# A mixture-of-experts layer whose activations are turned by transposing DMAs in place of TensorE

**Trace summary.** How to read it: one execution, slowest core, us unless ns; L and a number is a source line. 1 busy time by engine, 2 the same in 40 slices (tenths; PEclk the granted TensorE clock), 3 DMA queues, 4 the chain that set the end, 5 groups by cost and what they waited for, 6 DMA issues and landing times.

```text
span 490.6 us, 8319 instructions
## 1 busy us (share of the span) xinstructions
PE 382.6 (78%) x2669; PEld 259.7 (53%) x2690; DVE 368.9 (75%) x818; ACT 206.3 (42%) x476; POOL 250.6 (51%) x183
## 2 busy tenths in 40 slices
PE   3999577667687854799489898749999899999970
PEld 3876354434364654355278343529566566666640
DVE  1376989999999780457353679997999999988872
ACT  1785766337531020355327023213455455555430
POOL 0049499999999104012317989990579411111210
PEclk9999779999999975999879999966999999999995
DMA  8986702221000001111186976624753211111004
GB/s 255 284 294 191 250 0 62 75 101 43 23 21 0 1 0 50 44 49 34 33 219 253 392 257 235 217 65 120 280 176 104 76 39 38 38 38 38 18 17 116
DMA packets 25138, 55.75 MB, mean 114 GB/s; under 512 B 4608, under 2 KB 13792, under 8 KB 24736
## 3 DMA queue, kind: packets, MB, share of 16 engines
q1 hardware_dynamic: 15152, 43.31, 26.6%
q10 hardware_dynamic: 7840, 7.59, 5.8%
q0 software_dynamic: 2112, 4.41, 2.7%
HBM read 49.04 MB, written 9.50 MB: 119 GB/s over the span
## 4 chain that ended last, share of the span: by engine, by line
DVE 26%; PE 15%; issue 6%; DMA 2%; ACT 1%; DVEq 0%; SPq 0%; ACTq 0%; POOL 0%; POOLq 0%
PE ps L433 14%; DVE big L1544 4%; DVE ps L1538 4%; DVE big L1534 3%; DVE big L1698 2%; DVE big L1546 2%; DVE xn L1323 2%; DVE big L1691 1%; DMA big<-by_token 1%; DMA by_token<-big,tag_to 1%; PE ps L682 1%; DVE big L1509 1%; DVE tags L1525 1%; DVE big L1679 0%; DVE big L1482 0%
## 5 line engine op out<-in xcount | busy, mean ns | idle before, releaser
L433 PE MATMUL ps<-big 128*128 (+11 forms) x1477 | 241.7, 323 | 62.7 <-DVE big L1438 23.0
L433 PEld LDWEIGHTS ps<-big 128*128 128x128 bf16 (+4 forms) x1497 | 135.2, 115 | 137.4 <-issue 44.9
L1235 POOL DMA_INDIRECT by_token<-big,tag_to x24 | 24.0, 1001 | 120.7 <-DVE big L1509 78.1
L1199 POOL TENSOR_TENSOR big<-big 128x1536 bf16<-128x1536 f32 (+3 forms) x34 | 71.3, 2097 | 22.4 <-DMA big<-in_ex 13.2
L1438 DVE TENSOR_TENSOR_SCAN big<-big,ps 128x576 f32<-128x576 f32 x48 | 64.9, 1352 | 4.6 <-ACT big L1000 0.4
L1265 POOL TENSOR_TENSOR big<-big 128x1152 f32<-128x1152 f32 x23 | 60.3, 2622 | 1.8 <-DVE big L1438 0.4
L433 PE MATMUL ps<-big,ident 128*128 128x288 f32 x192 | 57.6, 428 | 1.2 <-DVE big L1468 1.2
L1000 ACT ACTIVATE big<-big,negA 128x280 f32<-128x280 f32 x96 | 42.3, 518 | 29.5 <-DVE big L1438 27.6
L1087 ACT ACTIVATE ps<-ps 128x256 f32<-128x256 f32 x63 | 23.2, 368 | 63.9 <-PE ps L433 55.6
L1056 ACT ACTIVATE big<-ps 128x512 bf16<-128x512 bf16 x79 | 47.1, 596 | 5.5 <-PE ps L682 5.4
L1208 POOL TENSOR_TENSOR big<-land 64x768 bf16<-64x768 f32 (+1 forms) x34 | 42.9, 1263 | 2.8
(11 more groups left out here) (167 smaller groups left out, 427.0 us busy)
## 6 DMA issues: line engine op xcount, KB each, us to landing
big<-in_ex SPq DMA_DIRECT2D x9, 768.0 KB, 4.9
land<-in_ex SPq DMA_DIRECT2D x18, 384.0 KB, 3.8
big<-in_ex SPq DMA_DIRECT2D x9, 576.0 KB, 5.9
big<-in_ex SPq DMA_DIRECT2D x8, 512.0 KB, 4.7
land<-in_ex SPq DMA_DIRECT2D x16, 256.0 KB, 2.8
big<-in_ex SPq DMA_DIRECT2D x8, 384.0 KB, 5.7
sorted<-in_blank SPq DMA_DIRECT2D x1, 2709.0 KB, 12.9
big<-sorted ACTq DMA_DIRECT2D x19, 129.0 KB
```

What stands on the lines that cost most here:

```text
L433: return nc.tensor.matmul(o_, l, r, start=start, stop=stop)
L1199: link(PV.tensor_tensor(wpair[L][:, e, lo:hi, 0], wf32[L][:, e, lo:hi], wpair[L][:, e, lo:hi, 1], ALU.subtract))
```

**Timings so far.**

| | before |
|---|---|
| median of 3 runs | 494.27 us (493.99 to 494.77) |
| profiled execution | 492.53 us |
| its span | 490.6 us |
| mean granted TensorE clock | 0.927 |
| TensorE busy | 382.6 us, 78% |
| TensorE weight loads | 259.7 us, 53% |
| VectorE busy | 368.9 us, 75% |
| ScalarE busy | 206.3 us, 42% |
| GpSimd busy | 250.6 us, 51% |

**Reference program.**

```python
def _expert(xf, W1, W2, W3):            # W1, W3: 192 x 768, W2: 768 x 192
    gate = jnp.minimum(xf @ W1, LIMIT)
    up = jnp.clip(xf @ W3, -LIMIT, LIMIT)
    return jax.nn.silu(gate) * up @ W2

scores = jnp.sqrt(jax.nn.softplus(flat @ gate_w))
_, indices = jax.lax.top_k(scores + gate_bias, 2)
weights = jnp.take_along_axis(scores, indices, axis=1)
weights = weights / jnp.clip(weights.sum(axis=-1, keepdims=True), 1e-06)
y = _expert(flat, w1s, w2s, w3s)        # the shared expert
...
return (y + routed).reshape(B, T, D)    # routed: weighted sum of the two chosen experts
```

**Patch.** In the second expert layer a transposing DMA, issued by SyncE, moves `hb` to `hT`. TensorE's transposes of it and ScalarE's copies are gone. `hb` and `hT` become rings of three, chosen by the chunk number within the tile (in the room of an unused tile `hf` and of the rings of two), and the down matmuls run four chunks behind gate and up, not three. VectorE waits for the transfer of chunk q-3 before it writes `hb` again, and SyncE waits for the down matmuls of chunk q-3 before it writes `hT` again.

Since SyncE is now taken by this, it issues all loads of the second layer's experts ahead of it, without the earlier wait for two tiles; the landing loads of the last two experts are issued by GpSimd, just before it splits them. Some semaphores are merged. The first expert layer stays as it was.

```diff
+RING = 3
+LAG_DOWN = 4
@@ class Tiles
-            def __init__(self, at, top):
+            def __init__(self, at, top, ring):
...
-                self.hf = carve(2 * CHUNK).rearrange("p (r c) -> p r c", r=2)
-                self.hb = carve(2 * CHUNK).bitcast(BF16).rearrange("p (r w c) -> p r w c", r=2, w=2)
-                self.hT = carve(2 * CHUNK).bitcast(BF16).rearrange("p (r k m) -> p r k m", r=2, k=4)
+                self.hb = carve(ring * CHUNK).bitcast(BF16).rearrange("p (r w c) -> p r w c", r=ring, w=2)
+                self.hT = carve(ring * CHUNK).bitcast(BF16).rearrange("p (r k m) -> p r k m", r=ring, k=4)
@@ SyncE
-            load_experts(1, range(early, LATE))
-            sp.wait_ge(sem("tx_mm1"), 2)
-            load_experts(1, range(LATE, L1.experts))
-
-            for k in range(2):
-                sp.wait_ge(sem(f"od_{k}"), 16 * ((L1.first + 1 - k) // 2))
-            sp.dma_start(shared, made_d[0:T].rearrange("(n p) c -> p n c", p=TP)).then_inc(sem("ld_shared"), 16)
+            for e in range(early, L1.experts):
+                load_whole(1, e)
+            for e in range(early, LATE):
+                load_landing(1, e)
+
+            def turn_h(q):
+                r = q % RING
+                sp.wait_ge(sem("h_split1"), q + 1)
+                if q >= RING:
+                    sp.wait_ge(sem("dn_mm1"), q - RING + 1)
+                sp.dma_start_transpose(tl[1].hT[:, r], tl[1].hb[:, r].rearrange("p w c -> p (w c)")).then_inc(
+                    sem(f"hT_made_{r}"), 16)
+
+            for q in range(L1.chunks * L1.tiles):
+                turn_h(q)
+                if q == L1.chunks * (L1.first + 5):
+                    for k in range(2):
+                        sp.wait_ge(sem(f"od_{k}"), 16 * ((L1.first + 1 - k) // 2))
+                    sp.dma_start(shared, made_d[0:T].rearrange("(n p) c -> p n c", p=TP)).then_inc(sem("ld_shared"), 16)
@@ TensorE, down
-                    ge(pe, sem(f"hT_done{L}"), q + 1)
+                    if L == 1:
+                        pe.wait_ge(sem(f"hT_made_{c}"), 16 * n + 16)
+                        r = c
+                    else:
+                        ge(pe, sem(f"hT_done{L}"), q + 1)
...
+                    if L == 1:
+                        last.then_inc(sem("dn_mm1"), 1)
@@ TensorE, step
-                        if not isinstance(n, int) or q >= 2:
+                        if L == 0 and q >= 2:
                             turn_h(q - 2, (CH * par + c) % 2)
-                        if not isinstance(n, int) or q >= 3:
-                            back = -((c - 3) // CH)
-                            down(q - 3, (CH * par + c + 1) % 2, n - back, (par + back) % 2, (c - 3) % CH, recent[back])
+                        if not isinstance(n, int) or q >= lag:
+                            back = -((c - lag) // CH)
+                            down(q - lag, (CH * par + c + 1) % 2, n - back, (par + back) % 2, (c - lag) % CH, recent[back])
@@ GpSimd
             for e in range(SPLIT_ATTN, L1.experts):
+                for n in range(2):
+                    pool.dma_start(land[:, n, 0:L1.b], a["ex1"][e][:, L1.a + n * L1.b:L1.a + (n + 1) * L1.b]).then_inc(
+                        sem(f"pool_land{n}"), 16)
                 split(1, e)
@@ VectorE, step
-                        ge(dve, sem(f"th_mm{L}"), q - 1)
-                        V.tensor_copy(t.hb[:, r, 0, :], up_ps).then_inc(sem(f"h_high{L}"), 1)
+                        if L == 1:
+                            ge(dve, sem(f"hT_made_{c}"), 16 * n)
+                            hb = t.hb[:, c]
+                        else:
+                            ge(dve, sem("th_mm0"), q - 1)
+                            hb = t.hb[:, r]
+                        V.tensor_copy(hb[:, 0, :], up_ps).then_inc(sem(f"h_high{L}"), 1)
```

More of the change, by code:

```diff
@@ L224, in __init__ @@
                 self.row = self.rows[:, 0]
-                self.xt = carve(TAGGED).bitcast(BF16).rearrange("p (r c) -> p r c", r=2)
                 self.xT = carve(2 * ROW // 2).bitcast(BF16).rearrange("p (r k m) -> p r k m", r=2, k=4)
@@ L228, in __init__ @@
                 self.up = carve(2 * CHUNK).rearrange("p (r c) -> p r c", r=2)
-                self.hf = carve(2 * CHUNK).rearrange("p (r c) -> p r c", r=2)
-                self.hb = carve(2 * CHUNK).bitcast(BF16).rearrange("p (r w c) -> p r w c", r=2, w=2)
-                self.hT = carve(2 * CHUNK).bitcast(BF16).rearrange("p (r k m) -> p r k m", r=2, k=4)
+                self.hb = carve(ring * CHUNK).bitcast(BF16).rearrange("p (r w c) -> p r w c", r=ring, w=2)
+                self.hT = carve(ring * CHUNK).bitcast(BF16).rearrange("p (r k m) -> p r k m", r=ring, k=4)
                 self.ot = carve(2 * D).rearrange("p (r d) -> p r d", r=2)
+                self.xt = carve(TAGGED).bitcast(BF16).rearrange("p (r c) -> p r c", r=2)
                 self.back = [big[0:TP, at + NT * D * k:at + NT * D * (k + 1)].rearrange("p (n d) -> p n d", n=NT)
@@ L237, in build @@
         tiles_cols = NT * TAGGED // 2 + TAGGED + ROW + 10 * CHUNK + 2 * D
-        tl = (Tiles(Y0 - tiles_cols, 1), Tiles(Y0 + L1.cols, 2))
+        tl = (Tiles(Y0 - tiles_cols, 1, 2), Tiles(Y0 + L1.cols, 2, RING))
         shared = carve(NT * D, TP).rearrange("p (n d) -> p n d", n=NT)
@@ L626, in experts @@
                 CH = lay.chunks
+                lag = LAG_DOWN if L == 1 else 3
                 split = [(0, 1), (2, 1), (0, 0)]
@@ L695, in down @@
                                             c == 0 and kk == 0 and k == 0, c == CH - 1 and kk == 1 and k == 2)
-                    if c == CH - 1:
-                        last.then_inc(sem(f"d_mm{L}"), 1)
+                    if L == 1:
+                        last.then_inc(sem("dn_mm1"), 1)
+                    elif c == CH - 1:
+                        last.then_inc(sem("d_mm0"), 1)
                 known = {}
@@ L761, in experts @@
                 Q = CH * lay.tiles
-                for q in range(Q - 3, Q):
-                    if q >= Q - 2:
+                for q in range(Q - lag, Q):
+                    if L == 0 and q >= Q - 2:
                         turn_h(q, q % 2)
@@ L990, in _ @@
             ln_exp(0)
-            act.wait_ge(sem("rings_clear"), 1)
+            act.wait_ge(sem("clear"), 2)
             for u in range(UNITS):
@@ L1100, in experts @@
                 sweep(act, L, step)
-                for q in range(CH * lay.tiles - 2, CH * lay.tiles):
-                    turned_h(q, q % 2)
                 if L == 0:
+                    for q in range(CH * lay.tiles - 2, CH * lay.tiles):
+                        turned_h(q, q % 2)
                     for n in range(lay.tiles - 2, lay.tiles):
@@ L1170, in _ @@
             act.dma_start(tl[1].rows[:, 1, :, 0:ROW].bitcast(F32), in_row).then_inc(sem("row_twice"), 16)
[L1171 to L1176, removed]
+            act.wait_ge(sem("route_dve"), 1)
+            nc.scalar.activation(rt[:, 1], rt[:, 0], ACT.Exp).then_inc(sem("route_act"), 1)
+            act.wait_ge(sem("route_dve"), 2)
+            nc.scalar.activation(rt[:, 3], rt[:, 2], ACT.Ln).then_inc(sem("route_act"), 1)
+            act.wait_ge(sem("route_dve"), 3)
+            nc.scalar.activation(rt[:, 5], rt[:, 4], ACT.Sqrt).then_inc(sem("route_act"), 1)
             act.preload_act_table(ACT.Silu)
@@ L1202, in split @@
                     half_of = part - 2
-                    pool.wait_ge(sem(f"ld_land{half_of}"), 16 * (pieces // 2 + 1))
+                    if L == 1 and e >= SPLIT_ATTN:
+                        pool.wait_ge(sem(f"pool_land{half_of}"), 16 * (e - SPLIT_ATTN + 1))
+                    else:
+                        pool.wait_ge(sem(f"ld_land{half_of}"), 16 * (pieces // 2 + 1))
                     f = land[:, half_of, 0:lay.b]
@@ L1240, in _ @@
             pool.wait_ge(sem("r_in"), 2)
-            PV.memset(xpad[:, :, :, 0:CONV - 1], 0.0).then_inc(sem("pads_clear"), 1)
-            PV.memset(dA_flat.rearrange("p (b t) -> p b t", t=S)[:, :, 0:1], 0.0).then_inc(sem("rings_clear"), 1)
+            PV.memset(xpad[:, :, :, 0:CONV - 1], 0.0).then_inc(sem("clear"), 1)
+            PV.memset(dA_flat.rearrange("p (b t) -> p b t", t=S)[:, :, 0:1], 0.0).then_inc(sem("clear"), 1)
             pool.wait_ge(sem("ln_xn"), NT)
@@ L1363, in _ @@
             norm_by_halves(0, rms)
-            dve.wait_ge(sem("pads_clear"), 1)
+            dve.wait_ge(sem("clear"), 1)
             dve.wait_ge(sem("ld_small"), 80)
@@ L1496, in made @@
                     shared_tile = isinstance(n, int) and n < lay.first
-                    dve.wait_ge(sem(f"d_mm{L}"), n + 1)
+                    if L == 1:
+                        dve.wait_ge(sem("dn_mm1"), CH * n + CH)
+                    else:
+                        dve.wait_ge(sem("d_mm0"), n + 1)
                     if lay.first:
@@ L1542, in step @@
                         dve.wait_ge(sem(f"h_made{L}"), q + 1)
-                        ge(dve, sem(f"th_mm{L}"), q - 1)
```

(29 more changed lines are left out.)

**Predicted.** VectorE was taken to set the pace in the second expert layer. From 494.3 us, 2.5 us came off for its short waits and 1 us was added for the end, giving 492.8 us, range 489.5 to 509.

**After the run.** Change in run time: +0.98%.

The changed kernel took 499.89 us (median of 14 runs), the kernel before 494.63 us in the same rounds: a ratio of 1.0098 with a 95% interval of 1.0068 to 1.0127. It is slower by about 5 us. A second set of rounds gave 497.84 us against 494.64 us, ratio 1.0073 (1.0039 to 1.0108). The profiled execution took 495.9 us, at the lower end of its runs, so its trace shows less loss than the median: a span of 494.1 us against 490.6 us.

What follows compares the result with a forecast made beforehand.

Steps and rivals of the forecast that it cites:

- VectorE sets the pace: Second expert layer's loop: VectorE takes 12.30 us for six chunks, waiting only 0.21 us; the change touches none of its operations.
- A gain of 2.5 us from VectorE's short waits: Second expert layer: removing VectorE's short waits saves 1 us over five loop rounds and 1.5 us over 15 shared chunks.
- A transfer may take 5.2 us before anything waits: Rings of three: cast, subtraction and one transfer must fit in three chunks, 6.15 us, leaving about 5.2 us per transfer.
- The strongest way to a slower kernel: Transposes landing after about 6.2 us, or holding the queue over 2.05 us: 2.37 us per chunk, about 511 us in all.
- An end longer by 1 to 2 us: After the last subtraction, a transposing DMA of 2.4 to 4 us must land, replacing a turn of 1.64 us.
- The moved loads at no price: GpSimd's own loads for the last two experts may delay its first store slightly, priced at nothing.

**Why the prediction was wrong.**

The prediction was 492.8 us, a slight gain; measured were 499.89 us against 494.63 us, ratio 1.0098 (1.0068 to 1.0127). Below, "the layer" runs from VectorE's second to its last subtraction of the second expert layer, "the end" from there to the end of the span.

**The main cause** of the loss is that the turned activations now come through a transposing DMA whose landing TensorE and VectorE wait for; eight of 42 recorded landings took over 3.5 us, where the median is 2.4 us. With the same number and size of transposes issued and TensorE as lightly loaded as in the changed kernel, but nothing waiting for a landing, the kernel took 493.99 us against 495.84 us, 0.996 of the time before (0.9923, from 0.9889 to 0.9958, without its four longest runs of twelve). With the waits it ran at 1.0098 and, in a second set of rounds, 1.0073. That the waits are needed for the loss is shown by this; in which way they cost the time is in part open, as told below. The traces put 2.9 to 5.2 us of this into the layer (123.21 us against 126.12 and 128.36 us) and about 2.5 us into its end (14.7 us against 17.1 and 17.3 us).

**VectorE sets the pace: right.** TensorE's and ScalarE's busy time fell by 9.6 and 31.7 us, VectorE's by 1.2 us, and an undisturbed round of the loop got no shorter, 12.42 us against 12.30 us.

**A gain of 2.5 us from VectorE's short waits, 0.2 us in each of five loop rounds and 0.1 us in each of 15 shared chunks: wrong.** This step took for granted that nothing would replace those waits. A loop round takes 12.42 us, not 12.1 us. With the turning on TensorE a round took 12.31 us with the down matmuls three chunks behind and 12.40 us with four, so at a lag of four the transposing DMAs gained nothing in a round even where no landing was late. With transposing DMAs, rings of six and a lag of five it took 12.12 us: the 0.2 us were there to be had, but not with this lag and these rings. In the 14 chunks from the second to the sixteenth VectorE needed 27.85 and 28.44 us, against 27.78 us before.

**A transfer may take 5.2 us before anything waits, and will take 2.4 to 4 us, so that inside the layer it costs nothing in the sum: the step that failed.** The median was indeed 2.4 us. The Trainium skill, "Advanced Engine Details and Errata", section "X-Bar Transpose (TRN2)", says that transpose DMAs are as fast as regular ones, and the trace agrees for the landing: 2.4 us against 2.5 us for a plain load of about the same size. But I priced one landing, alone. Of 42 recorded ones eight took over 3.5 us, up to 5.57 us (6.3 us in a second trace), beside GpSimd's landing loads, the load of shared rows and stores by token. TensorE then waited 0.5 to 1.8 us at a time, and VectorE for up to 0.7 us (1.8 us in the second trace). The room is smaller than 5.2 us too. That figure counts VectorE's wait for a buffer of the ring, but TensorE comes for the chunk first: in undisturbed rounds it starts the down matmuls 2.9 to 4.4 us after the transpose was issued. And SyncE starts a transpose only after the down matmuls three chunks back, so that one late landing can delay the next: by up to 0.7 us in one trace of the changed kernel, 1.5 us in the other. Without the loads of 384 and 432 KB in the layer the kernel still took 497.18 us, ratio 1.0065 (1.0039 to 1.0091): they are not the whole of it.

**The strongest way to a slower kernel: right in kind, wrong in form.** It had every landing at 6.2 us, and 511 us. What came was a median of 2.4 us with a few late ones, and 5 us.

**An end longer by 1 to 2 us, of which the sum took 1 us: right in size, in part by luck.** From the last subtraction to the end of the span it was 17.1 us, against 15.7 us: 0.93 us for the landing, as reasoned, and 0.45 us for the last matmuls, which the prediction did not name: they ran at half clock (granted clock 0.50), where they had run at 0.99 before.

**The moved loads at no price: wrong.** With the turning back on TensorE and the loads as moved, the kernel took 492.59 us, ratio 0.9964 (0.9936 to 0.9991). Together with the merged semaphores they gained about 2 us that I had not counted, so the transposing DMAs cost more than the result shows: 1.0098 - 0.9964, or 1.3%, is 6 to 7 us, and 1.0073 - 0.9964, from the same rounds, 5 to 6 us. Their traffic alone accounts for about 1 to 2 us of it, and it may be nothing: with unread transposes added the kernel took 494.60 us, ratio 0.9981 (0.9949 to 1.0013). The lag of four accounts for nothing in the time: with the turning on TensorE it gave 491.51 us, ratio 0.9952 (0.9924 to 0.9979).

**Open** is how the waits cost the time, and the part of TensorE's clock in it. Kept busy with four idle transposes per chunk, the changed kernel still took 499.77 us, ratio 1.0099. With six buffers and a lag of five, TensorE's waits for turned chunks fell from 9.7 to 1.5 us in the trace, and it still took 498.32 us, ratio 1.0105 (1.0072 to 1.0138): so the direct waits are not the whole account, and this trace does not show where its loss lies, as its layer is as long as before. In it TensorE waited once, for 2.4 us, for the plain load of a tile's rows. Only both together gave 496.08 us, ratio 1.0009 (0.9977 to 1.0041), with a mean granted clock of 0.923 where six buffers alone had 0.916. In five of the six traces in which something waits for a landing the clock fell to half inside the layer, once or twice, for 3.4 us each, and in none in which TensorE turns the data itself. But the trace without any wait on a transpose has such a fall too, so has the one with both edits, and the layers with six buffers are about equally long without and with the added work (125.22 and 125.74 us). The 0.45 us of the end are lost by the clock. That TensorE's light load together with its waits costs more than this by way of the clock is possible and not shown.

**What to carry to other kernels.**

Before moving work off an engine, check that it is the one that sets the pace; here TensorE lost 10 us of work and nothing came of it. A DMA put between two engines in a chain must be budgeted by its late landings beside every other transfer of the stage, not by its median, and by every wait that its rings and its lag add: here TensorE came for the data 2.9 to 4.4 us after the issue, not 5.2 us. When a change bundles several edits, time each by itself: here the small one, loads issued earlier and semaphores merged, gained about 2 us, and the large one lost about three times that.

**What the runs showed of the hardware.**

- A transposing DMA of a 128x512 bf16 tile in SBUF landed in 2.4 us where nothing slowed it, moved 512 packets of 256 bytes, and held SyncE's queue for 1.19 us in the median, where a plain DMA of SyncE held it for 0.43 us.
- Such transposes were slow beside other transfers, and these were slow beside them: a landing of 8.6 us beside two loads of 384 KB that took 5.0 and 7.9 us, where the same two loads took 3.8 and 4.2 us without transposes in the layer; a store by token beside the 432 KB load took 5.4 us with transposes and 3.8 us without, and 2.3 us alone.
- A landing was late, about 5 us, with no wide load in sight; a 16 KB packet of the instruction queue, 2.00 us long, stood in the packet record of that time.
- The granted clock fell to half (1.2 GHz) for 3.4 us at a time inside the layer, in one trace at 377.82 us, when a wait of 3.51 us for a turned chunk had just ended, in another around the end of a wait of 2.4 us for a row load. Over its runs the mean clock of a kernel was 0.916 to 0.925 where TensorE waited for transposes, and 0.927 to 0.930 where it turned the data itself; with light load and no wait it was 0.924 over all runs, and the time was not longer than before.
